# Another hand-written order of the steady bodies in the third phase of a five-layer fused kernel

## The chip, the cores and the metric

One Trainium2 chip, one core. The metric is the time of one execution on the device in microseconds, and the median over the runs is compared. Times below are from one profiled execution and from three timed runs of the kernel before.

## The reference, cut to what matters

Images and text become tokens of width 256 (`C`), and four residual layers follow. The third phase of the kernel computes the last two, a delta-rule attention and a router over eight experts:

```python
proj = normed @ w_qkvb + b_qkvb
q, k, v, beta_pre = jnp.split(proj, 4, axis=-1)
beta = jax.nn.sigmoid(beta_pre)
...
def step(S, inp):
    q_t, k_t, v_t, beta_t = inp
    retrieval = jnp.einsum('bhij,bhj->bhi', S, k_t)
    S = S + jnp.einsum('bhi,bhj->bhij', beta_t * (v_t - retrieval), k_t)
    o_t = jnp.einsum('bhij,bhj->bhi', S, q_t)
    return (S, o_t)
_, out_t = lax.scan(step, S0, (q, k, v, beta))
...
return x + scan_out @ w_out + b_out
...
probs = jax.nn.softmax(logits, axis=-1)
weights = jnp.max(probs, axis=-1)
top1 = jnp.argmax(probs, axis=-1)
y_all = jnp.einsum('bsd,eod->bseo', x, expert_w) + expert_b
```

`step` is sequential: each of the 165 tokens needs the state `S` of the one before. All else works on whole chunks of tokens.

## The kernel before, in words

Three phases run one after the other: `phase_tokens` (embedding and the first layer), `phase_experts` (the expert layer) and `phase_delta` (L1502 on). Only the third is touched. It cuts the tokens into 14 chunks of `CH` = 12 steps; a chunk is also three tiles (`NT3`) of 128 rows. The 128 partitions hold 32 batch rows times four groups of heads in the recurrence, and rows of tokens elsewhere.

The phase is a software pipeline. In one period, `body(n2, n1, c, p, r)` works on five chunks at a time: `c` is in the recurrence, `n2` and `n1` are the two chunks ahead (norms; then projection to q, k, v, beta), `p` is the one behind (output projection, second norm, logits) and `r` the one behind that (experts). `schedule(eng, body)` calls the body for each period: the first six are written out, then a loop of four turns with two periods each, then the last four. Every engine has a `body` of its own, a list of calls in the order in which it issues them, and engines wait for one another by semaphores alone. So the order within an engine is what is written there, and an instruction that waits holds up all that stand behind it on its engine.

VectorE runs the recurrence. `retrieve(c, t)` makes `mk` from the state and the keys (L2403), reduces it (L2405), scales it (L2407) and forms the outer product `ou` (L2408); `update(c, t)` subtracts that from the state `S` (L2415), once GpSimd's `times_q` of the step before has read the state. Between the steps stand `keys_sums` and `keys_end` (L2422 to L2430) for `n1`, and `router_a` and `router_b` (L2440 to L2455) for `r`.

GpSimd computes the output of each step: `times_q(c, t)` multiplies state and query after update t (`d_mq`, L1774), `halves(c, t)` adds the halves of it (`d_fold`, L1786). Among them stand `add_base(p)` (L1796, the residual sum, which needs all of `d_wo`), `means3` and `rstd3` for `p` (L1732; L1759 to L1765), `means1` and `rstd1` for `n2` (L1724; L1741 to L1750, with a power at L1745) and `beta_sum(n1)` (L1802).

TensorE sums the folded halves (`reduce`, L1967; `reduce(p, 2)` opens a period and needs `fold` of step 11), transposes (`turn_norm`, `turn_o`, `turn_d`, all L1846; `turn_pair`, L1935), projects (`project`, `project_out`, `logits`, all L1853) and multiplies the expert pairs (`multiply_pair`, L1949 to L1954).

ScalarE evacuates each of these (`reduced` L2229, `normed` L2109, `projected` L2117, `turned_o` L2158, `projected_out` L2165 which writes `d_wo`, `turned_d`, `turned_pair` L2210, `out_row` L2216 with a DMA issue), makes the norms (`norm_row` L2103, `norm_d` L2171, the sums and squares), weighs the expert inputs (`weigh_tile`, L2202, eight instructions) and prepares keys and betas (`key_squares`, `key_inverse`, `beta_logs`, `betas`) and one column per step (`value`, L2237). The output `O` of a chunk goes to `o_rows` by DMA and comes back transposed as `d_otm` before `turn_o`; the SyncE queue does this and isn't changed.

`late_body` replaces the body in the period where `p` is the last chunk, on TensorE and ScalarE; it isn't changed either.

Of the kernel before, what the change touches and what calls it, by code (L numbers as in the profile page):

```python
# [1501 lines left out]
def phase_delta(nc, A, K, s_turn, acc_rows, proj_rows, o_rows, out):  # L1502
# [5 lines left out]
    with ctx:  # L1508
# [200 lines left out]
        def _(pool):  # L1709
# [94 lines left out]
            def body(n2, n1, c, p, r):  # L1804
# [34 lines left out]
        def _(pe):  # L1839
# [170 lines left out]
            def body(n2, n1, c, p, r):  # L2010
# [20 lines left out]
                multiply_pair(r, 0, 0)  # L2031
                multiply_pair(r, 0, 1)
                turn_pair(r, 0, 3)
                multiply_pair(r, 0, 2)
                turn_pair(r, 1, 0)
                multiply_pair(r, 0, 3)
                turn_pair(r, 1, 1)
                reduce(c, 0)
                turn_pair(r, 1, 2)
# [12 lines left out]
                multiply_pair(r, 2, 0)  # L2052
                logits(p, 0)
                multiply_pair(r, 2, 1)
                logits(p, 1)
                turn_pair(r, 2, 3)
# [7 lines left out]
        def _(act):  # L2064
# [216 lines left out]
            def body(n2, n1, c, p, r):  # L2281
# [3 lines left out]
                value(c, 2)  # L2285
                exps(r)
# [7 lines left out]
                projected(n1, 0)  # L2294
                weigh_tile(r, 0)
                value(c, 4)
                turned_o(p, 0)
                normed(n1, 2)
                value(c, 5)
# [4 lines left out]
                value(c, 6)  # L2304
                projected(n1, 2)
                projected_out(p, 1)
                turned_o(p, 2)
                turned_pair(r, 0, 0)
                turned_weights(r)
                projected_out(p, 2)  # L2310
                sum_row3(p, 0)
                turned_pair(r, 0, 1)
                base_row(n1, 0)
                value(c, 7)
                turned_pair(r, 0, 2)
                value(c, 8)
                base_row(n1, 1)
                sum_row3(p, 1)
                turned_pair(r, 0, 3)
                sum_row3(p, 2)  # L2320
                key_squares(n1)
                turned_pair(r, 1, 0)
                squares3(p, 0)
                base_row(n1, 2)
                out_row(r, 0)
                squares3(p, 1)
# [3 lines left out]
                weigh_tile(r, 2)  # L2330
                sum_row(n2, 0)
                reduced(c, 0)
                turned_pair(r, 1, 2)
                value(c, 10)
                norm_d(p, 0)
                sum_row(n2, 1)
                norm_d(p, 1)
                sum_row(n2, 2)
                beta_logs(n1)
                squares1(n2, 0)  # L2340
                turned_pair(r, 1, 3)
                value(c, 11)
                reduced(c, 1)
                turned_d(p, 0)
                norm_d(p, 2)
                turned_d(p, 1)
                turned_pair(r, 2, 0)
                out_row(r, 1)
                turned_d(p, 2)
                squares1(n2, 1)  # L2350
                betas(n1)
                turned_pair(r, 2, 1)
# [205 lines left out]
```

## Time and profile before

| what | value |
|---|---|
| median of three runs | 2401.83 us (2399.64 to 2402.86) |
| the profiled execution's own time | 2402.5 us |
| its span | 2400.7 us |
| TensorE matmul, busy | 1986.2 us (83%) |
| VectorE, busy | 1643.5 us (68%) |
| ScalarE, busy | 1213.9 us (51%) |
| GpSimd, busy | 912.9 us (38%) |

The shares are over three phases. The recurrence of the third runs from 1291 us to 2280 us, and the rest of the span is its tail. In a timeline row stand the start, the duration, engine and line, operation, output and inputs with their shapes, how many instructions are merged, and in brackets the idle time just before and who ended it. A wait inside an instruction is part of its duration.

### The profile page before, as it was taken

To read this page: it belongs to the slowest core of one execution; us is meant where nothing else is said; L and a number is where in the kernel's file an instruction comes from. 1 tells how busy PE (TensorE), PEld (TensorE's weight loads), DVE (VectorE), ACT (ScalarE), POOL (GpSimd) and SP (SyncE) were. 2 spreads that over 40 slices of the span, in tenths; PEclk is the share of its full clock that TensorE was granted. 3 is DMA by queue.
4 is the path that set the end of the run, shared out by engine and by line. 5 is a ranking of instruction groups with operands and counts; after the bars stand their busy time and mean duration, and the time that the engine had idled before them with its cause. 6 is when DMAs were issued, how large, how long until landed. Compare 5 with 4: busy or idle time off the path is not lost. (4 is left out here: it accounts for less than half of the span.)

```text
span 2400.7 us, 27863 instructions
## 1 busy us (share of the span) xinstructions
PE 1986.2 (83%) x8174; PEld 1358.3 (57%) x8174; DVE 1643.5 (68%) x2144; ACT 1213.9 (51%) x2669; POOL 912.9 (38%) x625
## 2 busy tenths in 40 slices
PE   6799999999971199999954349898899898998788
PEld 3466666666640176777631236565666565666676
DVE  2788888888835631240005999999999998999900
ACT  1478787877740022122213236556566556566444
POOL 0000000000000134343223777777787777877710
PEclk7899999999995599999977679999999999999898
DMA  3000000000003022223112222221222221222000
GB/s 129 20 13 26 13 25 19 19 25 12 23 12 147 11 52 74 63 62 96 25 33 75 51 50 77 77 78 54 58 55 75 79 75 46 51 67 71 20 20 10
DMA packets 103624, 119.40 MB, mean 50 GB/s; under 512 B 34903, under 2 KB 93351, under 8 KB 101210
## 3 DMA queue, kind: packets, MB, share of 16 engines
q1 hardware_dynamic: 86534, 101.93, 14.7%
q0 software_dynamic: 11520, 10.85, 2.8%
q10 hardware_dynamic: 5460, 5.41, 0.8%
q8 instruction: 39, 0.64, 0.1%
q14 instruction: 71, 0.58, 0.1%
HBM read 68.60 MB, written 49.52 MB: 49 GB/s over the span
## 5 line engine op out<-in xcount | busy, mean ns | idle before, releaser
L1774 POOL TENSOR_TENSOR d_mq<-d_state,d_qkvb 128x1024 f32<-128x1024 f32 x165 | 389.4, 2360 | 192.9 <-DVE d_state L2415 190.3
L1954 PE MATMUL d_py<-c_wex,d_xt 128*128 128x256 f32 x1344 | 329.0, 389 | 0.9 <-ACT d_xt L2210 0.7
L1954 PEld LDWEIGHTS d_py<-c_wex,d_xt 128*128 128x128 f32 x1344 | 246.4, 192 | 48.0 <-issue 12.3
L1786 POOL TENSOR_TENSOR d_fold<-d_mq 128x512 f32<-128x512 f32 x165 | 236.4, 1433 | 23.0 <-POOL d_mq L1774 22.8
L2415 DVE TENSOR_TENSOR d_state<-d_state,d_outer 128x1024 f32<-128x1024 f32 x165 | 232.1, 1407 | 9.8 <-POOL d_mq L1774 3.8
L343 POOL COPY h<-imgs 128x148 f32 (+1 forms) x16 | 6.3, 399 | 604.1 <-DVE xh L909 585.4
L1967 PE MATMUL d_po<-d_fold,c_ident 128*128 128x256 f32 x672 | 175.5, 420 | 61.5 <-POOL d_fold L1786 61.5
L2405 DVE TENSOR_REDUCE d_pk<-d_mk 128x64 f32<-128x1088 f32 x165 | 213.7, 1295 | 15.5 <-DVE d_mk L2403 1.9
L2403 DVE TENSOR_TENSOR d_mk<-d_state,d_pk 128x1024 f32<-128x1024 f32 x165 | 201.1, 1219 | 10.8 <-issue 6.5
L2408 DVE TENSOR_TENSOR d_outer<-d_u,d_pk 128x1024 f32<-128x1024 f32 x165 | 201.4, 1220 | 5.7
L1967 PEld LDWEIGHTS d_po<-d_fold,c_ident 128*128 128x128 f32 x672 | 140.9, 215 | 88.8 <-POOL d_fold L1786 54.6
L1853 PE MATMUL d_pj<-c_wqkvb,d_nt 128*128 128x512 f32 x336 | 186.0, 680 | 0.0
L1273 PE MATMUL e_pd<-e_w,e_hid 128*110 128x256 f32 x768 | 177.9, 385 | 0.0
L1151 POOL DMA_INDIRECT e_gz<-z_rows,e_cidx x48 | 55.7, 1160 | 290.6 <-issue 249.3
L443 PE MATMUL ps<-ck,wck 128*128 128x330 f32 x512 | 157.1, 444 | 4.7 <-issue 2.6
L1162 POOL DMA_INDIRECT acc_rows<-e_oo,e_cidx x48 | 92.1, 1919 | 174.9 <-DVE e_oo L1424 140.9
L453 PE MATMUL ps<-hid,wcv 128*128 128x330 f32 x512 | 157.4, 440 | 0.0
L1273 PEld LDWEIGHTS e_pd<-e_w,e_hid 128*110 128x110 f32 x768 | 130.4, 175 | 44.1 <-issue 16.6
L1424 DVE TENSOR_SCALAR e_oo<-e_pd,e_ckept 110x256 f32<-110x256 f32 x48 | 23.2, 483 | 192.5 <-PE e_pd L1273 192.1
L1201 ACT ACTIVATE e_hid<-e_pu,e_w 128x330 f32<-128x330 f32 x128 | 68.7, 537 | 169.5 <-PE e_pu L1258 169.5
L1258 PE MATMUL e_pu<-e_yt,e_w 128*128 128x330 f32 x512 | 144.6, 443 | 0.0
L2202 ACT ACTIVATE d_xw<-d_dd,d_wm 128x256 f32<-128x256 f32 x336 | 138.1, 497 | 7.1 <-DVE d_wm L2455 7.1
(289 smaller groups left out, 3771.8 us busy)
## 6 DMA issues: line engine op xcount, KB each, us to landing
proj_rows<-d_pr SPq DMA_DIRECT2D x42, 512.0 KB, 2.6
d_qkvb<-proj_rows SPq DMA_DIRECT2D x56, 384.0 KB, 6.7
e_w<-in_w SPq DMA_DIRECT2D x8, 1028.0 KB
e_w<-in_w SPq DMA_DIRECT2D x8, 1024.0 KB
d_h<-acc_rows SPq DMA_DIRECT2D x42, 128.0 KB
o_rows<-d_o SPq DMA_DIRECT2D x56, 96.0 KB, 2.1
d_otm<-o_rows SPq DMA_DIRECT2D x42, 128.0 KB, 2.1
out_dram<-d_outb ACTq DMA_DIRECT2D x41, 128.0 KB
```

What stands on the lines that cost most here:

```text
L443: last = V.matmul(ps[:, UB + f % 2, 0:NP], wck[:, c, f * 128:(f + 1) * 128], compc(ck[k.par], c), start=c == 0, stop=c == CT - 1)
L453: last = V.matmul(ps[:, DB + m, 0:NP], wcv[:, f, m * 128:(m + 1) * 128], hid[:, f, :], start=f == 0, stop=f == FT - 1)
L1273: last = V.matmul(pd[0:ROWT, j, 0:C], hid[g][:, f, j * ROWT:(j + 1) * ROWT], w2[s][:, f, :], start=False, stop=f == FT - 1)
L1774: V.tensor_tensor(heads(mq[t % 2][:]), heads(S[:]), along_i(D[c.par][:, t, 0:HD]), ALU.mult).then_inc(s_mq, 1)
L1786: V.tensor_tensor(out, x[:, :, 0:DH // 2], x[:, :, DH // 2:], ALU.add).then_inc(s_fold, 1)
L1853: last = V.matmul(out, x[:, c, :], w[:, c, :], start=False, stop=c == CT - 1)
L1954: last = V.matmul(py[:, 0:C], xt[q % 2][:, n // CT, c, :], wex[:, c, e * C:(e + 1) * C], start=False, stop=q == NQ - 1 and n == 2 * CT - 1)
L1967: last = V.matmul(po[:, 0:C], ident[:], x[:, :, j, :], start=j == 0, stop=j == DH // 2 - 1)
L2403: l_step.then(V.tensor_tensor(mk[t % 2][:, :, 0:DH].rearrange("p (h i) j -> p h i j", h=HH), heads(S[:]), along_i(k), ALU.mult))
L2405: V.tensor_reduce(rk, mk[t % 2][:], AX.X, ALU.add).then_inc(s_rk, 1)
L2408: l_step.then(V.tensor_tensor(heads(ou[:]), u[:].rearrange("p (h i) -> p h i", h=HH).unsqueeze(3).broadcast_to([128, HH, DH, DH]), along_i ...
L2415: V.tensor_tensor(S[:], S[:], ou[:], ALU.subtract).then_inc(s_st, 1)
```

## The change

In each engine's steady body the calls are written in another order; no call is added, dropped or altered. On VectorE `router_a` and `keys_sums` move behind the next `retrieve`.

```diff
@@ -1813,25 +1813,25 @@
                 times_q(c, 4)
                 add_base(p)
                 halves(c, 4)
+                means3(p)
                 times_q(c, 5)
                 halves(c, 5)
-                means3(p)
                 times_q(c, 6)
                 halves(c, 6)
                 times_q(c, 7)
+                rstd3(p)
                 halves(c, 7)
-                rstd3(p)
                 times_q(c, 8)
-                means1(n2)
                 halves(c, 8)
                 times_q(c, 9)
-                beta_sum(n1)
                 halves(c, 9)
                 times_q(c, 10)
+                means1(n2)
+                beta_sum(n1)
                 halves(c, 10)
-                rstd1(n2)
                 times_q(c, 11)
                 halves(c, 11)
+                rstd1(n2)
...
@@ -2018,42 +2018,42 @@
                 turn_o(p, 0)
                 project(n1, 1)
+                turn_o(p, 1)
                 project_out(p, 0)
-                turn_o(p, 1)
+                turn_o(p, 2)
                 project(n1, 2)
                 project_out(p, 1)
-                turn_o(p, 2)
...
                 multiply_pair(r, 1, 1)
+                turn_pair(r, 2, 0)
                 turn_d(p, 0)
-                turn_pair(r, 2, 0)
-                reduce(c, 1)
                 multiply_pair(r, 1, 2)
                 turn_d(p, 1)
+                multiply_pair(r, 1, 3)
                 turn_pair(r, 2, 1)
-                multiply_pair(r, 1, 3)
+                reduce(c, 1)
                 turn_pair(r, 2, 2)
+                multiply_pair(r, 2, 0)
                 turn_d(p, 2)
-                multiply_pair(r, 2, 0)
...
@@ -2282,78 +2282,78 @@
-                value(c, 2)
-                exps(r)
                 norm_row(n1, 0)
                 norm_row(n1, 1)
                 reduced(p, 2)
                 normed(n1, 0)
+                exps(r)
+                value(c, 2)
+                value(c, 3)
+                normed(n1, 1)
                 norm_row(n1, 2)
-                normed(n1, 1)
-                value(c, 3)
                 projected(n1, 0)
...
                 projected(n1, 1)
+                weigh_tile(r, 1)
                 projected_out(p, 0)
                 turned_o(p, 1)
-                weigh_tile(r, 1)
...
                 sum_row3(p, 0)
-                turned_pair(r, 0, 1)
+                sum_row3(p, 1)
+                sum_row3(p, 2)
+                turned_pair(r, 0, 2)
+                turned_pair(r, 0, 3)
+                squares3(p, 0)
...
+                out_row(r, 1)
+                key_inverse(n1)
+                turned_pair(r, 2, 0)
+                beta_logs(n1)
...
@@ -2458,8 +2458,8 @@
                 retrieve(c, 0)
                 update(c, 0)
+                retrieve(c, 1)
                 router_a(r)
-                retrieve(c, 1)
                 update(c, 1)
                 router_b(r)
                 retrieve(c, 2)
@@ -2474,8 +2474,8 @@
                 retrieve(c, 7)
                 update(c, 7)
+                retrieve(c, 8)
                 keys_sums(n1)
-                retrieve(c, 8)
                 update(c, 8)
```

GpSimd, the end of a period, before (`d_mq` and `d_fold` with their buffer's number; the first row stands within step 9):

```order
L1802 TENSOR_TENSOR d_bab<-d_bab,d_bneg 128x768
L1786 TENSOR_TENSOR d_fold1<-d_mq1 128x64x8
L1774 TENSOR_TENSOR d_mq0<-d_state,d_qkvb1 128x1024
L1786 TENSOR_TENSOR d_fold1<-d_mq0 128x64x8
L1741 TENSOR_SCALAR d_rs1<-d_sq1 128x3
L1742 TENSOR_SCALAR d_rs1<-d_sq1 128x3
L1745 TENSOR_TENSOR d_rs1<-d_rs1,d_negh 128x6
L1749 TENSOR_SCALAR d_onep<-d_rs1 128x3
L1750 TENSOR_TENSOR d_shift1<-d_rs1,d_mean1 128x6
L1774 TENSOR_TENSOR d_mq1<-d_state,d_qkvb1 128x1024
L1786 TENSOR_TENSOR d_fold1<-d_mq1 128x64x8
```

and now, from step 10:

```order
L1774 TENSOR_TENSOR d_mq0<-d_state,d_qkvb1 128x1024
L1724 TENSOR_SCALAR d_mean1<-d_sums1 128x3
L1802 TENSOR_TENSOR d_bab<-d_bab,d_bneg 128x768
L1786 TENSOR_TENSOR d_fold1<-d_mq0 128x64x8
L1774 TENSOR_TENSOR d_mq1<-d_state,d_qkvb1 128x1024
L1786 TENSOR_TENSOR d_fold1<-d_mq1 128x64x8
L1741 TENSOR_SCALAR d_rs1<-d_sq1 128x3
L1742 TENSOR_SCALAR d_rs1<-d_sq1 128x3
L1745 TENSOR_TENSOR d_rs1<-d_rs1,d_negh 128x6
L1749 TENSOR_SCALAR d_onep<-d_rs1 128x3
L1750 TENSOR_TENSOR d_shift1<-d_rs1,d_mean1 128x6
```

`beta_sum` (L1802) moved from step 9 to step 10, behind `means1` (L1724), and `rstd1` (L1741 to L1750) from ahead of the last step's `d_mq` to behind its `d_fold`.

TensorE, the middle of a period, before, from the first multiplication of the second tile's experts (`d_h`, `c_eb`) on:

```order
L1949 MATMUL d_py<-d_h,c_ident 128x256
L1950 MATMUL d_py<-c_eb,d_wt 128x256
L1954 MATMUL d_py<-c_wex,d_xt 128x256 x4
L1935 MATMUL d_pj<-c_ident,d_xw 128x128 x4
L1954 MATMUL d_py<-c_wex,d_xt 128x256 x4
L1846 MATMUL d_pt<-c_ident,d_dd 128x128 x2
L1935 MATMUL d_pj<-c_ident,d_xw 128x128 x4
L1967 MATMUL d_po<-d_fold,c_ident 128x256 x8
```

and now:

```order
L1949 MATMUL d_py<-d_h,c_ident 128x256
L1950 MATMUL d_py<-c_eb,d_wt 128x256
L1954 MATMUL d_py<-c_wex,d_xt 128x256 x4
L1935 MATMUL d_pj<-c_ident,d_xw 128x128 x4
L1954 MATMUL d_py<-c_wex,d_xt 128x256 x4
L1935 MATMUL d_pj<-c_ident,d_xw 128x128 x4
L1846 MATMUL d_pt<-c_ident,d_dd 128x128 x2
L1954 MATMUL d_py<-c_wex,d_xt 128x256 x4
L1846 MATMUL d_pt<-c_ident,d_dd 128x128 x2
L1954 MATMUL d_py<-c_wex,d_xt 128x256 x4
```

The first transposes of `d_dd` (`turn_d`) now stand behind a `turn_pair` and not ahead of it, and the reduction of `d_fold` two expert multiplications later.

## Rows read from the trace of the kernel before

**Rows 1.** By line, VectorE, 1290 to 2290 us: xcount | busy us, mean ns | idle us before

```profile
L2415 DVE TENSOR_TENSOR d_state<-d_state,d_outer 128x1024 f32<-128x1024 f32 x165 | 232.1, 1407 | 9.8 <-POOL d_mq L1774 3.8
...
L2408 DVE TENSOR_TENSOR d_outer<-d_u,d_pk 128x1024 f32<-128x1024 f32 x165 | 201.4, 1220 | 5.7
```

**Rows 2.** Busy us (instructions) of one period: PE, PEld, DVE, ACT, POOL; clock, DMA share, GB/s

```profile
1791.32:1864.42 73.10, 66.59 (x291) 46.52 (x292) 68.97 (x73) 44.51 (x116) 55.53 (x37) 0.95 0.25 65
```

**Rows 3.** Timeline of VectorE, one period: start us, us, what [idle before <-releaser]

```profile
1789.28 1.77 DVE L2415 TENSOR_TENSOR d_state<-d_state,d_outer 128x1024 f32<-128x1024 f32 x1
...
1796.50 1.84 DVE L2415 TENSOR_TENSOR d_state<-d_state,d_outer 128x1024 f32<-128x1024 f32 x1
...
1802.96 1.23 DVE L2415 TENSOR_TENSOR d_state<-d_state,d_outer 128x1024 f32<-128x1024 f32 x1
...
1820.85 1.23 DVE L2415 TENSOR_TENSOR d_state<-d_state,d_outer 128x1024 f32<-128x1024 f32 x1
...
1826.30 2.54 DVE L2415 TENSOR_TENSOR d_state<-d_state,d_outer 128x1024 f32<-128x1024 f32 x1
...
1833.06 1.77 DVE L2415 TENSOR_TENSOR d_state<-d_state,d_outer 128x1024 f32<-128x1024 f32 x1
```

**Rows 4.** Timeline of GpSimd, the same period

```profile
1791.54 1.35 POOL L1745 TENSOR_TENSOR d_rs<-d_rs,d_negh 128x6 f32<-128x6 f32 x1 [0.18 <-POOL d_rs L1742]
...
1793.45 2.35 POOL L1774 TENSOR_TENSOR d_mq<-d_state,d_qkvb 128x1024 f32<-128x1024 f32 x1
1795.99 1.28 POOL L1786 TENSOR_TENSOR d_fold<-d_mq 128x512 f32<-128x512 f32 x1 [0.18 <-POOL d_mq L1774]
...
1822.26 2.36 POOL L1774 TENSOR_TENSOR d_mq<-d_state,d_qkvb 128x1024 f32<-128x1024 f32 x1 [1.61 <-DVE d_state L2415]
1825.95 1.81 POOL L1796 TENSOR_TENSOR d_h<-d_wo,d_base 128x768 f32<-128x768 f32 x1 [1.33 <-ACT d_wo L2165]
1827.72 2.27 POOL L1786 TENSOR_TENSOR d_fold<-d_mq 128x512 f32<-128x512 f32 x1
1829.92 2.37 POOL L1774 TENSOR_TENSOR d_mq<-d_state,d_qkvb 128x1024 f32<-128x1024 f32 x1
1832.47 1.28 POOL L1786 TENSOR_TENSOR d_fold<-d_mq 128x512 f32<-128x512 f32 x1 [0.18 <-POOL d_mq L1774]
1833.86 1.06 POOL L1732 TENSOR_SCALAR d_mean<-d_sums 128x3 f32<-128x3 f32 x1
```

**Rows 5.** Timeline of TensorE, the same period and the last steady one

```profile
1797.40 3.72 PE L1967 MATMUL d_po<-d_fold,c_ident 128*128 128x256 f32 x16 [0.75 <-POOL d_fold L1786]
...
1809.01 0.44 PE L1846 MATMUL d_pt<-c_ident,d_otm 128*128 128x128 f32 x2 [1.97 <-DMA d_otm<-o_rows]
...
1847.75 0.66 PE L1846 MATMUL d_pt<-c_ident,d_dd 128*128 128x128 f32 x2 [3.05 <-ACT d_dd L2171]
...
2282.23 0.41 PE L1846 MATMUL d_pt<-c_ident,d_dd 128*128 128x128 f32 x2 [2.79 <-ACT d_dd L2171]
```

**Rows 6.** Timeline of ScalarE, start of the same period

```profile
1799.03 1.08 ACT L2103 ACTIVATE d_hn<-d_h,d_shift,d_rs 128x256 f32<-128x256 f32 x2
1801.15 0.38 ACT L2229 ACTIVATE d_o<-d_po 128x256 f32<-128x256 f32 x1 [1.04 <-PE d_po L1967]
```

**Rows 7.** Timelines of VectorE and GpSimd where the loops turn

```profile
1867.47 1.22 DVE L2403 TENSOR_TENSOR d_mk<-d_state,d_pk 128x1024 f32<-128x1024 f32 x1 [2.09 <-issue]
...
1873.16 2.35 POOL L1774 TENSOR_TENSOR d_mq<-d_state,d_qkvb 128x1024 f32<-128x1024 f32 x1 [2.81 <-DVE d_state L2415]
```

**Rows 8.** Timelines of GpSimd and VectorE in the second period

```profile
1392.59 1.81 POOL L1796 TENSOR_TENSOR d_h<-d_wo,d_base 128x768 f32<-128x768 f32 x1 [4.17 <-ACT d_wo L2165]
...
1398.03 1.23 DVE L2415 TENSOR_TENSOR d_state<-d_state,d_outer 128x1024 f32<-128x1024 f32 x1 [2.69 <-POOL d_mq L1774]
```

**Rows 9.** Timeline of VectorE before the first step

```profile
1289.98 0.21 DVE L2428 COPY d_pk<-d_inv 128x48 f32<-128x48 f32 x1 [7.45 <-ACT d_inv L2148]
```

**Rows 10.** TensorE in stretches of 3 us: busy us (instructions), granted clock, DMA share, GB/s

```profile
1848.00:1851.00 3.00, 3.00 (x11) 0.52 0.01 3
```

More of the change, by code:

```diff
@@ L2031, in body @@
                 multiply_pair(r, 0, 0)
+                turn_pair(r, 0, 3)
                 multiply_pair(r, 0, 1)
-                turn_pair(r, 0, 3)
+                turn_pair(r, 1, 0)
                 multiply_pair(r, 0, 2)
-                turn_pair(r, 1, 0)
+                turn_pair(r, 1, 1)
                 multiply_pair(r, 0, 3)
-                turn_pair(r, 1, 1)
+                turn_pair(r, 1, 2)
                 reduce(c, 0)
-                turn_pair(r, 1, 2)
                 multiply_pair(r, 1, 0)
@@ L2042, in body @@
                 multiply_pair(r, 1, 1)
+                turn_pair(r, 2, 0)
                 turn_d(p, 0)
-                turn_pair(r, 2, 0)
-                reduce(c, 1)
                 multiply_pair(r, 1, 2)
                 turn_d(p, 1)
+                multiply_pair(r, 1, 3)
                 turn_pair(r, 2, 1)
-                multiply_pair(r, 1, 3)
+                reduce(c, 1)
                 turn_pair(r, 2, 2)
+                multiply_pair(r, 2, 0)
                 turn_d(p, 2)
-                multiply_pair(r, 2, 0)
                 logits(p, 0)
+                turn_pair(r, 2, 3)
                 multiply_pair(r, 2, 1)
                 logits(p, 1)
-                turn_pair(r, 2, 3)
                 multiply_pair(r, 2, 2)
@@ L2290, in body @@
                 normed(n1, 0)
+                exps(r)
+                value(c, 2)
+                value(c, 3)
+                normed(n1, 1)
                 norm_row(n1, 2)
[L2292 to L2293 removed]
                 projected(n1, 0)
+                normed(n1, 2)
+                turned_o(p, 0)
                 weigh_tile(r, 0)
                 value(c, 4)
[L2297 to L2299 removed]
                 projected(n1, 1)
+                weigh_tile(r, 1)
                 projected_out(p, 0)
                 turned_o(p, 1)
[L2303 to L2304 removed]
+                value(c, 5)
                 projected(n1, 2)
@@ L2307, in body @@
                 turned_o(p, 2)
+                turned_weights(r)
                 turned_pair(r, 0, 0)
-                turned_weights(r)
                 projected_out(p, 2)
+                turned_pair(r, 0, 1)
+                value(c, 6)
                 sum_row3(p, 0)
-                turned_pair(r, 0, 1)
+                sum_row3(p, 1)
[3 more added lines that the diff above has]
+                squares3(p, 0)
+                value(c, 7)
                 base_row(n1, 0)
-                value(c, 7)
-                turned_pair(r, 0, 2)
+                key_squares(n1)
+                turned_pair(r, 1, 0)
+                squares3(p, 1)
                 value(c, 8)
                 base_row(n1, 1)
[L2318 to L2324, printed above, removed]
                 out_row(r, 0)
-                squares3(p, 1)
                 turned_pair(r, 1, 1)
@@ L2330, in body @@
                 weigh_tile(r, 2)
+                base_row(n1, 2)
+                turned_pair(r, 1, 2)
+                norm_d(p, 0)
+                turned_pair(r, 1, 3)
+                norm_d(p, 1)
                 sum_row(n2, 0)
+                sum_row(n2, 1)
                 reduced(c, 0)
-                turned_pair(r, 1, 2)
                 value(c, 10)
-                norm_d(p, 0)
-                sum_row(n2, 1)
-                norm_d(p, 1)
+                norm_d(p, 2)
+                turned_d(p, 0)
+                out_row(r, 1)
+                key_inverse(n1)
+                turned_pair(r, 2, 0)
+                beta_logs(n1)
+                value(c, 11)
+                value(n1, 0)
                 sum_row(n2, 2)
-                beta_logs(n1)
+                reduced(c, 1)
+                turned_d(p, 1)
+                turned_pair(r, 2, 1)
+                turned_d(p, 2)
                 squares1(n2, 0)
[L2341 to L2349, printed above, removed]
                 squares1(n2, 1)
+                turned_pair(r, 2, 2)
                 betas(n1)
-                turned_pair(r, 2, 1)
-                turned_pair(r, 2, 2)
                 squares1(n2, 2)
-                key_inverse(n1)
-                value(n1, 0)
                 value(n1, 1)
```

## The prediction

> **What bounds the kernel now.** The change touches only the third phase, so I read the time there, first by line [rows 1]. VectorE steps the recurrence 165 times. Its state update (L2415) is 128x1024 elements like the outer product (L2408), but it averages 1407 ns against 1220. Over 165 steps that is 232.1 - 201.4 = 30.7 us of stretch inside an instruction, and this is the largest thing that an order can win back. Next, one period of twelve steps [rows 2]: of 73.10 us VectorE is busy 68.97 and TensorE 66.59, so both are nearly full and either may end up as the bound.
>
> The steps of that period on VectorE [rows 3] show where it stretches. From the end of one update (1828.84) to the start of the next (1833.06) are 4.22 us of other VectorE work, and an undisturbed update takes 1.23. Four updates are longer: 1.77, 1.84, 2.54 and 1.77, that is 0.55 + 0.62 + 1.32 + 0.55 = 3.04 us. GpSimd's rows say why [rows 4]: each time one of its instructions is under way when the update starts, and the update ends about 1.08 us after that one (add_base ends at 1827.76, update 5 at 1828.84). It holds the other way too: fold(4), behind that update, takes 2.27 instead of 1.28. So the two exclude each other. This is the exclusive lock of the Trainium skill, page "SBUF — State Buffer", section "Who interferes with whom"; by that rule the trace agrees.
>
> After an update, GpSimd needs 0.18 + 2.36 (times_q) + 0.18 + 1.28 (halves) = 4.0 us of the 4.22. Any extra piece put there stretches the next update; only where VectorE has extra work of its own (keys_sums, routers, keys_end) is there room.
>
> TensorE waits for others in four places [rows 5]: 0.75 us for fold(11), 1.97 for o rows, 3.05 for norm_d behind rstd3, and in the last steady period 2.79 for the same. Its chain from fold(11) over the output projection to d_wo releases add_base, which arrived 1.33 us late [rows 4]. That is the 2.54 us update.
>
> **The change part by part**, for an ordinary period, in us after update 11 of the chunk before ends (1791.05).
>
> *beta_sum and means1 after times_q(10).* beta_sum adds 768 elements a partition, as add_base does: 1.81 [rows 4]. means1 is a 3-element operation; means3, the same, shows 1.06, most of it a wait for the update beside it, and the pieces of rstd1 (two of them fit between the power's end at 1792.89 and times_q at 1793.45) are some 0.25 each; I take 0.2. From the end of update 10: 0.18 + 2.36 + 0.2 + 1.81 is about 4.5; VectorE wants to start at 4.22; so 0.15 stretch instead of 0.55. fold(10) falls behind the update. times_q(11) starts 1.08 after it and fold(11) ends 4.9 after it, as behind update 5 in the old trace (1829.92 and 1833.75 against 1828.84). In the old order rstd1 stood ahead of times_q(11), and fold(11) ended at 6.22. Gain 0.4, and TensorE's chain is freed 1.3 earlier.
>
> *rstd1 last.* Its first two pieces fit before update 0, which starts at 5.45 and ends at 6.68. The power and what follows took 1.91 (1791.54 to 1793.45), and now come after it. So times_q(0) starts at 8.5 instead of 7.5, its fold ends 3.82 later at 12.3, and update 1, which wants to start 4.62 after update 0 (11.3), ends at 13.4: 0.9 stretch in place of update 0's 0.62. Had the power started first, it would hold update 0 by up to 1.35; that is the bad end, about 0.4 a period. Update 1 ended at 13.14 before.
>
> *The chain to d_wo.* norm_row(0) can start at 8.6 and norm_row(1) ends at about 9.7; the reduce on TensorE, 3.72 long, ends at 8.7. The evacuation of O, behind both norm_rows now (1.08 for the two [rows 6]), starts at 9.7 against 10.1. The DMAs behind it and TensorE's work up to d_wo are the same pieces, and weigh_tile(1), now ahead of projected_out(0), fits beside a projection. I take 0.4 earlier: add_base at 34.5 instead of 34.9, done at 36.3, update 5 ends at 37.4 against 37.79. Stretch 0.7 instead of 1.32. Bounds: add_base can't start before times_q(4) is done, so at most 0.7 more is won; and a chain that is 1 us later costs 1 us.
>
> *means3 before times_q(5).* GpSimd is already behind update 5 there, and means3 no longer hides beside an update: some 0.27 later, so update 6 stretches 0.82 instead of 0.55. ScalarE's three sums must be ready by then: three passes of a norm_row's size are about 1.6 us, and add_base ends 2.2 before the fold does. I cost the wait at nothing; if ScalarE is late, it is paid in full.
>
> *rstd3 before halves(7)*, with keys_sums moved behind retrieve(8). GpSimd's window before update 8 keeps its size, so VectorE pays nothing. norm_d comes about 2.4 earlier, and turn_d(0) stands one turn_pair later: TensorE's 3.05 wait goes. In an ordinary period that buys nothing directly: TensorE then waits longer for the next fold(11), in place of 0.75. router_a and keys_sums on VectorE are moved past one retrieve; same window again, more room for logits and squares.
>
> Sum of an ordinary period: 0.15 + 0.9 + 0.7 + 0.82 = 2.57 against 3.04: 0.5 us won. Eight periods have this pattern, some with less stretch at update 5: 4.0 us.
>
> *The others.* Three periods begin with the loops' turn: VectorE waits 2.09 us there, and GpSimd has 2.81 us of idle time before times_q(0) [rows 7]. rstd1 now falls into it. If GpSimd's own turn of the loop takes all of these 2.8, times_q(0) comes at about 10.4 and update 1 stretches some 0.7. I take 0, between 0.3 won and 0.7 lost each. The second period has VectorE waiting 2.69 for times_q(5), because add_base waited 4.17 for d_wo [rows 8]: freed 1.3 earlier, that gives 1.3. The first gives 0.4 at update 11, the last steady one costs 0.3 at update 6. The start of the recurrence waits for key_inverse, after betas [rows 9]; the two change places and beta_logs moves later: 0, within 1 us either way.
>
> *The tail.* In the last steady period TensorE is the bound from 2282.23 on. rstd3 comes 1.5 to 2.4 sooner, so 2.2 of its 2.79 wait goes and everything behind moves up. In the very last body out_row(1) with its DMA issue now stands ahead of turned_pair(2,0) with no reduce to cover it: the evacuation is 0.38, as that of O [rows 6], and the issue and the waits around it have no row here; I take 1.1 in all, between 0.4 and 2.1. Net 1.1.
>
> Sum: 4.0 + 0 + 1.3 + 0.4 - 0.3 + 0 + 1.1 = 6.5 us. The profiled execution took 2402.5 us (span 2400.7): 2396.0. The median of the runs is 0.7 below it, so **2395.3 us**.
>
> **Rivals.**
> 1. *The stretch only changes place* (no difference). Update and GpSimd exclude each other, and no operation is removed. My 0.5 is a difference of four small numbers, each good to 0.2 at best. For it: if d_wo isn't earlier, updates 1 and 6 grow by about what 11 and 0 lose. Then only the tail and the second period are left, 2 us: 2400.
> 2. *TensorE's clock* (slower). The row after the 3.05 wait shows a granted clock of 0.52, the level of 1.2 GHz [rows 10]; the engine had been idle before it. The new order moves that idle time to just ahead of the reduce that starts the chain to d_wo. If all of the reduce then runs at the lower level, its 3.72 becomes 7.4 and it ends at 12.4. ScalarE would have taken the result at 9.7, so the O rows, d_wo and add_base come up to 2.7 later than in my forecast, and update 5 stretches by as much; in nine periods 24 us, 2420. With the low level over a good half of it the delay is 1.5, 14 us in all: 2409, which I take as its price. It decides from a reduce that ends later than 9.7. Against it: one us of slack is there, and the reduce is the only heavy piece ahead of the O rows. The page "TensorE: Matmul & The Clock Gate", section "HAM oscillation — how this bites in real kernels", of the Trainium skill says that a wait repeated in every turn can make the clock fall in every turn; that is a rule against this change, and by that rule [rows 10] agree for the old place.
> 3. *The chain comes free* (more gain). If d_wo gets 1 us earlier, the rest of update 5's stretch goes, 0.7 in nine periods: 2389.
>
> **How the numbers follow.** Forecast (2391 to 2398): 0.45. Rival 1 (2397 to 2403): 0.27. Rival 2, with a late ScalarE in the same place: 0.18, 2402 to 2420. Rival 3: 0.10. A measurement here can tell about 0.2%, 4.8 us, from no change: faster means below 2397.0. Faster: most of the forecast and rival 3, 0.52. Within: rival 1 and what is left of the forecast, 0.32. Slower (above 2406.6): 0.16. The range of 8 in 10 goes from 2387 (rival 3, with the bad ends above not met) to 2406.
>
> **What would show it.** In the profile after: L2415's mean near 1380 ns; update 0 short and update 1 long; the update after add_base below 2 us in ordinary periods; L1774 after rstd1 starting 8.5 us into a period; TensorE's wait for d_dd near 0 and its wait for the fold at 2 to 3 us; periods of 72.6 us. I am wrong if periods stay at 73.1 or grow, if add_base still waits over 1 us for d_wo, or if means3 waits for the sums.

## The result, and the profile after

The changed kernel takes 2390.74 us in the median of five runs (2386.53 to 2393.91), the kernel before 2402.86 (2399.64 to 2404.70). The ratio is 0.995, with an interval of 0.9933 to 0.9967: faster by 0.5%. The profiled execution took 2388.85 us, its span is 2387.1, so 13.6 us less than before; the sum of the prediction had 6.5.

The groups by line on VectorE, to be set beside [rows 1]:

```profile
line engine op names shapes xcount | busy us, mean ns | idle before us <-releasers
L2415 DVE TENSOR_TENSOR d_state<-d_state,d_outer 128x1024 f32<-128x1024 f32 x165 | 219.5, 1331 | 11.6 <-POOL d_mq L1774 6.5
...
L2408 DVE TENSOR_TENSOR d_outer<-d_u,d_pk 128x1024 f32<-128x1024 f32 x165 | 201.3, 1220 | 5.7
```

The stretch in the updates is now 219.5 - 201.3 = 18.2 us; it was 30.7, so 12.5 less. Not all of that is won. From the first L2403 to the last L2430 VectorE is busy 870.0 us instead of 882.7, but the time between the two fell by only 9.9 us (937.6 to 927.7): it waits 2.7 us more. The other 3.7 of the 13.6 us lie ahead of the recurrence and in the tail. The forecast mean of L2415 was 1380 ns, the measured one is 1331.

The timeline of the period that answers to [rows 2 to 6] (it starts at 1787.82; start, duration, engine, line, in brackets the idle time before and its releaser):

```profile
start us, us, engine line op out<-in xcount [idle before <-releaser]
1787.82 0.96 DVE L2430 TENSOR_TENSOR d_pk<-d_qkvb,d_pk 128x768 f32<-128x768 f32 x1 [0.24 <-DVE d_pk L2428]
...
1792.35 3.72 PE L1967 MATMUL d_po<-d_fold,c_ident 128*128 128x256 f32 x16 [1.74 <-POOL d_fold L1786]
...
1792.94 1.35 POOL L1745 TENSOR_TENSOR d_rs<-d_rs,d_negh 128x6 f32<-128x6 f32 x1 [0.18 <-POOL d_rs L1742]
...
1793.00 1.23 DVE L2415 TENSOR_TENSOR d_state<-d_state,d_outer 128x1024 f32<-128x1024 f32 x1
...
1794.87 2.36 POOL L1774 TENSOR_TENSOR d_mq<-d_state,d_qkvb 128x1024 f32<-128x1024 f32 x1
...
1796.11 0.38 ACT L2229 ACTIVATE d_o<-d_po 128x256 f32<-128x256 f32 x1
...
1798.84 1.22 DVE L2415 TENSOR_TENSOR d_state<-d_state,d_outer 128x1024 f32<-128x1024 f32 x1
...
1803.78 0.44 PE L1846 MATMUL d_pt<-c_ident,d_otm 128*128 128x128 f32 x2 [1.79 <-DMA d_otm<-o_rows]
...
1820.78 1.81 POOL L1796 TENSOR_TENSOR d_h<-d_wo,d_base 128x768 f32<-128x768 f32 x1 [0.29 <-issue]
...
1822.16 1.52 DVE L2415 TENSOR_TENSOR d_state<-d_state,d_outer 128x1024 f32<-128x1024 f32 x1
...
1822.56 2.27 POOL L1786 TENSOR_TENSOR d_fold<-d_mq 128x512 f32<-128x512 f32 x1
```

Updates 0 and 1 (1793.00 and 1798.84) are both short, and update 5 (1822.16) has 0.3 of stretch where it had 1.32 [rows 3]. The power of rstd1 starts 0.06 us ahead of update 0 and takes 1.35, as it does alone; the update takes 1.23. Neither holds the other. In periods 2, 3 and 12, outside the loop, it is otherwise. The same two engines in period 12 (it starts at 2147.35):

```profile
2152.44 1.23 DVE L2415 TENSOR_TENSOR d_state<-d_state,d_outer 128x1024 f32<-128x1024 f32 x1
2152.68 2.20 POOL L1745 TENSOR_TENSOR d_rs<-d_rs,d_negh 128x6 f32<-128x6 f32 x1 [0.18 <-POOL d_rs L1742]
...
2158.00 1.27 POOL L1786 TENSOR_TENSOR d_fold<-d_mq 128x512 f32<-128x512 f32 x1 [0.18 <-POOL d_mq L1774]
2158.11 2.23 DVE L2415 TENSOR_TENSOR d_state<-d_state,d_outer 128x1024 f32<-128x1024 f32 x1
```

Here the update came first, the power waited for its end (2.20), and fold(0) then started 0.11 ahead of update 1 and stretched it by 1.0. This is the stretch that the prediction had for every period (0.9).

By stretches of time (a period goes from one start of L2430 to the next; I number them from 0, so the prediction's first and second are 0 and 1; gains in us):

| stretch | before | after | gain forecast | gain measured |
|---|---|---|---|---|
| up to the first L2403 | 1291.22 | 1290.10 | 0 | 1.1 |
| period 0, from there | 66.25 | 65.86 | 0.4 | 0.4 |
| period 1 | 71.38 | 70.98 | 1.3 | 0.4 |
| periods 2, 4 (written out; first of the loop) | 71.36, 73.01 | 72.27, 73.62 | 1.0 | -1.5 |
| periods 3, 12 | 71.81, 71.60 | 70.65, 70.43 | 1.0 | 2.3 |
| periods 5, 7, 9, 11 | 72.95, 73.10, 73.18, 72.91 | 71.00, 71.29, 71.02, 70.99 | 2.0 | 7.8 |
| periods 6, 8, 10 (the loop's turn) | 73.34, 73.26, 73.43 | 73.34, 73.07, 73.16 | 0 | 0.5 |
| period 13 and the tail | 171.9 | 169.3 | 0.8 | 2.6 |

So the four ordinary periods inside the loop (5, 7, 9, 11) gave four times what they were priced at, and two periods got slower.

Of the other signs that the prediction named, TensorE's wait for d_dd is gone in the ordinary periods, as forecast (3.05 before), and its wait for the fold is 1.74 us at most, where 2 to 3 were forecast. One sign of being wrong did come: add_base waits over 1 us for d_wo in periods 1, 2 and 4 (3.45, 1.80 and 1.96; before 4.17, 0.94 and 2.54).

### The profile page after: what moved, and what is told of

Read it like the earlier page. It is cut to its first block and busy times, and to the rows that moved or that the text cites. A ratio compares the mean times of both kernels' runs of the same rounds, so it can differ in the third digit from the quotient of the medians.

```text
span 2387.1 us, 27838 instructions
## 1 busy us (share of the span) xinstructions
PE 1970.9 (83%) x8174; PEld 1349.2 (57%) x8174; DVE 1630.9 (68%) x2144; ACT 1212.5 (51%) x2669; POOL 890.9 (37%) x625
## 3 DMA queue, kind: packets, MB, share of 16 engines
q10 hardware_dynamic: 5460, 5.41, 0.8%
## 5 line engine op out<-in xcount | busy, mean ns | idle before, releaser
L1954 PE MATMUL d_py<-c_wex,d_xt 128*128 128x256 f32 x1344 | 333.5, 393 | 12.5 <-ACT d_xt L2210 12.5
L2415 DVE TENSOR_TENSOR d_state<-d_state,d_outer 128x1024 f32<-128x1024 f32 x165 | 219.5, 1331 | 11.6 <-POOL d_mq L1774 6.5
L2403 DVE TENSOR_TENSOR d_mk<-d_state,d_pk 128x1024 f32<-128x1024 f32 x165 | 201.3, 1220 | 17.8 <-issue 6.7
L1967 PE MATMUL d_po<-d_fold,c_ident 128*128 128x256 f32 x672 | 165.2, 402 | 57.6 <-POOL d_fold L1786 56.9
L2408 DVE TENSOR_TENSOR d_outer<-d_u,d_pk 128x1024 f32<-128x1024 f32 x165 | 201.3, 1220 | 5.7
L1967 PEld LDWEIGHTS d_po<-d_fold,c_ident 128*128 128x128 f32 x672 | 133.3, 203 | 82.2 <-POOL d_fold L1786 50.2
L1853 PE MATMUL d_pj<-c_wqkvb,d_nt 128*128 128x512 f32 x336 | 176.8, 651 | 0.0
```

The source lines that it names most:

```text
L1853: last = V.matmul(out, x[:, c, :], w[:, c, :], start=False, stop=c == CT - 1)
L1954: last = V.matmul(py[:, 0:C], xt[q % 2][:, n // CT, c, :], wex[:, c, e * C:(e + 1) * C], start=False, stop=q == NQ - 1 and n == 2 * CT - 1)
L1967: last = V.matmul(po[:, 0:C], ident[:], x[:, :, j, :], start=j == 0, stop=j == DH // 2 - 1)
L2403: l_step.then(V.tensor_tensor(mk[t % 2][:, :, 0:DH].rearrange("p (h i) j -> p h i j", h=HH), heads(S[:]), along_i(k), ALU.mult))
L2408: l_step.then(V.tensor_tensor(heads(ou[:]), u[:].rearrange("p (h i) -> p h i", h=HH).unsqueeze(3).broadcast_to([128, HH, DH, DH]), along_i ...
L2415: V.tensor_tensor(S[:], S[:], ou[:], ALU.subtract).then_inc(s_st, 1)
```

## The experiments

Every ratio is to the kernel before on the same chip. All kernels are edits of the changed one, but for the one with GpSimd's order alone.

### The changed kernel again

No edit.

> The changed kernel itself, beside the other three on the same chip, for comparisons below 5 us. Both theories: 2387 to 2393, a ratio of 0.995 to the kernel before; where its executions differ, the difference should lie in the reduce ahead of the O rows (3.7 or over 5 us long) and in the wait of add_base for d_wo.

Measured: 2390.65 us (2382.37 to 2393.42), 0.9941 (0.9924 to 0.9957). In its profile one turn of the loop, period 8, takes 74.74 us instead of 73.07. The windows of TensorE there (us, busy and count, granted clock, DMA share, GB/s):

```profile
core 0: us, PE busy (x), PEclk, DMA share, GB/s
...
1855.00:1860.00 5.00, 2.86 (x17) 1.00 0.00 0
1860.00:1865.00 5.00, 5.00 (x16) 0.58 0.01 3
...
1875.00:1880.00 5.00, 4.82 (x7) 0.50 0.43 102
```

TensorE waited 2.14 us for a d_xt at 1857.70, then ran at a granted clock of 0.58, so mostly at the 1.2 GHz level (0.50). Its reduce started at 1867.15, 1.0 later than in the other turns, and after one more idle time the projection ran at 0.50. d_wo came late, add_base waited 2.75 for it, VectorE 1.93 for times_q. So one such wait costs this period 1.7 us, in the place that was expected. It isn't what makes the whole execution longer. The two profiled spans of this kernel are 2391.6 and 2387.1 us; of the 4.5 us between them 3.5 lie ahead of the first L2430 of the third phase (1286.75 and 1283.26), 0.7 between the first and the last L2430 and 0.3 in the tail.

### Who starts first: the power and update 0

```
+ V.tensor_scalar(rs1[:, 1, :], sq1[:], ...).then_inc(s_pv, 1)
+ pool.wait_ge(s_pv, k.of(2, 1))
  V.tensor_scalar(rs1[:, 1, :], sq1[:], ...)
```

> The changed kernel with one more small tensor_scalar and one more wait ahead of the power of rstd1, so that the power starts about 0.4 us later: 0.3 after update 0 in the four ordinary periods of the loop, instead of 0.06 ahead of it. Theory A (the power and the update settle it by who starts first; a power already under way neither holds the update nor waits for it): in those four periods the power takes 2.1 to 2.2 us instead of 1.35, times_q(0) comes at +8.7 instead of +7.5, update 1 stretches by 1.0 and update 5 by 0.5 to 1.0 again; 1.8 each, with 0.4 in each of the four periods where the power is late already, +8.5 us in all: about 2399. Theory B (the gain comes from the places alone): only the added 0.4 us shows, the power stays at 1.35, update 1 stretches by at most 0.1: 2391 to 2393.

Measured: 2397.11 us (2383.51 to 2400.25), 0.9975 (0.996 to 0.9989). The profiled execution was the fastest of twelve, so its periods are to be read and not its total; what the slower ones have more is not seen. An ordinary period of the loop:

```profile
1789.89 1.23 DVE L2418 TENSOR_TENSOR d_state<-d_state,d_outer 128x1024 f32<-128x1024 f32 x1
1790.22 2.11 POOL L1748 TENSOR_TENSOR d_rs<-d_rs,d_negh 128x6 f32<-128x6 f32 x1 [0.18 <-POOL d_rs L1745]
1795.74 2.03 DVE L2418 TENSOR_TENSOR d_state<-d_state,d_outer 128x1024 f32<-128x1024 f32 x1
```

Theory A holds for the power (2.11 behind the update) and for update 1 (0.8 of stretch in all four). The four periods are 71.8 to 72.2 us, 0.8 to 0.9 longer, 3.4 in all. So of the 7.8 us that they won, 3.4 hang on the power's start; the rest is read from rows, and no run takes it away alone. The rest of A's 1.8, more stretch at update 5, did not come: as update 1 is late, update 5 is too. And in period 12 update 1 got *short*: the later GpSimd started fold(0) at 2158.64, 0.14 behind it, and the period took 69.62 us instead of 70.43. Neither theory had that.

```
  times_q(c, 11)
+ variances1(n2)      # the two tensor_scalars of rstd1
  halves(c, 11)
  rstd1(n2)
```

> The changed kernel with the two tensor_scalars of rstd1 moved ahead of halves(11), the power and the rest stay last. The power starts some 0.45 us earlier, so ahead of update 0 in the written-out periods too. Theory A (who starts first): in the written-out periods 2, 3, 4 and 12 the power takes 1.35 instead of 2.2 to 2.4 and update 1 no longer stretches by 1.0; the fold(11) is 0.2 later, which costs nothing; 4 us won, about 2387. Theory B (the power is held by any update beside it, or the 1.35 of the loop has another cause): the power stays at about 2, at most 1 us is won, 2390 to 2391.

Measured: 2390.32 us (2387.12 to 2393.30), 0.9953 (0.9936 to 0.9971). Period 12:

```profile
2156.39 1.36 POOL L1748 TENSOR_TENSOR d_rs<-d_rs,d_negh 128x6 f32<-128x6 f32 x1
2156.48 1.23 DVE L2419 TENSOR_TENSOR d_state<-d_state,d_outer 128x1024 f32<-128x1024 f32 x1
```

The power starts 0.09 ahead, takes 1.36, and the period is 69.44 us instead of 70.43: theory A for the mechanism. But the total is that of the change. What the written-out periods won, ordinary ones gave back (71.72, 72.61, 72.64; only the fourth is at 71.00), against A's claim that a fold(11) 0.2 later costs nothing. TensorE then waits 2.18 for it, and its reduce is of two lengths. Windows of TensorE round the reduce in period 7 and in period 11:

```profile
core 0: us, PE busy (x), PEclk, DMA share, GB/s
1792.00:1797.50 5.50, 5.42 (x18) 0.69 0.07 22
...
2085.30:2089.10 3.80, 3.75 (x18) 1.00 0.09 31
```

At a clock of 0.69 the reduce ends 10.4 us into the period and the period takes 72.6; at 1.00 it ends at 8.7 and it takes 71.0. This is the mechanism of rival 2, but the 1.6 us aren't the reduce's alone. The projection behind d_otm ran low too in periods 7 and 9 (3.07 and 3.38 us instead of 1.98). Period 5 has that alone, with a reduce of 3.72 and a projection of 3.05, and takes 71.72. Nor does the length of the wait decide it alone: at the start of period 13 TensorE waits 2.46 us for the fold both here and in the changed kernel, and the reduce behind it takes 5.41 here and 3.72 there. In the ordinary periods of the changed kernel the wait is at most 1.74, and the reduce has no such length.

### Who starts first: fold(0) and update 1

```
  times_q(c, 0)
+ pause(c)            # two memsets of one column and a wait for them
  halves(c, 0)
```

> The changed kernel with more work on GpSimd: two memsets of one column and a wait between times_q(0) and halves(0), so that fold(0) starts about 0.4 us later. Theory A (between GpSimd and the update the one that starts first runs, the other is held): in the written-out periods 2, 3 and 12 fold(0) started 0.1 ahead of update 1 and stretched it by 1.0; now it starts some 0.3 behind it, is itself held (2.2 instead of 1.27), and update 1 takes 1.22. These periods get 1 us shorter although GpSimd has more to do (69.5 to 70 in periods 3 and 12), looped periods stay at 71.0: 2387 to 2389. Theory B (what GpSimd has under way beside the update costs VectorE its time in either order): update 1 stretches by 1.0 to 1.4 as before, 2391 to 2393.

Measured: 2384.03 us (2377.95 to 2393.35), 0.9928 (0.9906 to 0.9950). Period 12:

```profile
2155.75 0.10 POOL L1793 MEMSET d_nap<- 128x1 f32 x1
2156.22 2.20 POOL L1788 TENSOR_TENSOR d_fold<-d_mq 128x512 f32<-128x512 f32 x1 [0.37 <-POOL d_nap L1793]
...
2156.07 1.22 DVE L2425 TENSOR_TENSOR d_state<-d_state,d_outer 128x1024 f32<-128x1024 f32 x1
```

Theory A for the mechanism, with a median 3 us below its range: fold(0) starts 0.15 behind the update and takes 2.20, the update 1.22, and the period takes 69.49 us instead of 70.46, although GpSimd does more. Period 3 takes 69.66 instead of 70.66, in another way: its times_q(0) comes 6.56 us into it and not 8.1, after an update 11 stretched by 0.95. Period 2 stays at 72.5, since its add_base waits 2.70 for d_wo, and the ordinary periods take 71.1 to 71.5: there fold(0) is ahead of update 1 as before, but now so near that it stretches it by 0.1 to 0.3. This kernel is the fastest of all; its lead over the change beside it is 6.6 us in the medians, but the two intervals overlap, and its periods account for some 2 of it.

### What rstd1, means1 and beta_sum are tied to

```
  halves(c, 10)
+ rstd1(n2)
  times_q(c, 11)
  halves(c, 11)
- rstd1(n2)
```

> The changed kernel with rstd1 back ahead of times_q(11), all else as changed. Theory A (the move of rstd1 carries the gain of the ordinary periods): update 0 stretches by 0.6 again, fold(11) ends 1.3 later, the O rows and d_wo with it, update 5 stretches by 0.7 to 1.3 again; ordinary periods of 72.5 to 73.0, 6 to 9 us in all: 2397 to 2400. Theory B (the order on TensorE and ScalarE frees the chain to d_wo by itself): update 0 costs 0.6 in six periods, update 5 stays short; 2393 to 2395.

Measured: 2430.01 us (2427.47 to 2439.59), 1.013 (1.0107 to 1.0153). Neither theory. A period of the loop on TensorE:

```profile
1893.70 5.40 PE L1967 MATMUL d_po<-d_fold,c_ident 128*128 128x256 f32 x16 [4.34 <-POOL d_fold L1786]
```

rstd1 itself waits for nothing. But means1 and beta_sum now stand ahead of halves(10), and with rstd1 ahead of times_q(11) both extra loads lie between the same two steps. In nearly all periods the reduce starts 7.5 to 8.5 us into the period; before it was 6.1, in the changed kernel mostly 4.5 to 4.8. Then it runs at the low clock for a part, 5.40 instead of 3.72, and ScalarE's exps, which now stand behind its evacuation, hold VectorE's router by up to 3.2 us.

```
  times_q(c, 8)
+ means1(n2)
  halves(c, 8)
  times_q(c, 9)
+ beta_sum(n1)
  halves(c, 9)
  times_q(c, 10)
- means1(n2)
- beta_sum(n1)
```

> The changed kernel with means1 and beta_sum back behind times_q(8) and times_q(9), rstd1 stays last. Theory A (an instruction of GpSimd that starts ahead of the update holds it until its own end): beta_sum stretches update 10 or the halves behind it so that the update beside halves(9) is longer by some 0.55 instead of 0.17 in eleven periods, 4 us more: 2394 to 2396. Theory B (the stretch only changes place, the total of an ordinary period stays): 2390 to 2392.

Measured: 2475.84 us (2466.19 to 2481.98), 1.0303 (1.028 to 1.0325). Again neither:

```profile
1895.49 0.24 POOL L1724 TENSOR_SCALAR d_mean<-d_sums 128x3 f32<-128x3 f32 x1 [7.85 <-ACT d_unread L2075]
...
1899.46 2.75 DVE L2415 TENSOR_TENSOR d_state<-d_state,d_outer 128x1024 f32<-128x1024 f32 x1 [4.39 <-POOL d_mq L1774]
```

means1 waits 7.85 us for sum_row, which ScalarE's new order makes later; halves(8) and times_q(9) are queued behind it, and VectorE waits 4.39 for times_q.

### The orders apart

The kernel before with GpSimd's new order alone:

> The kernel before with GpSimd's new order alone. Theory A (GpSimd's order carries the gain by itself): updates as in the profile of the changed kernel, 2391 to 2396. Theory B (the three orders belong together): the old ScalarE order has squares1(n2, 0) 10 us ahead of the place where GpSimd's new order gives means1, so ScalarE stands still in every period, the evacuations and value(11) behind it come late, VectorE waits for them; up to 9 us in each of twelve periods, 2440 to 2510.

Measured: 2530.37 us (2525.49 to 2531.83), 1.0524 (1.0501 to 1.0547): theory B, above its upper end. On ScalarE, in a period of the loop:

```profile
1925.49 0.51 ACT L2082 ACTIVATE d_unread<-d_h,d_mean 128x256 bf16<-128x256 f32 x1 [11.17 <-POOL d_mean L1724]
```

squares1 waits 11.17 us for means1, with the evacuations, the value of step 11 and key_inverse behind it.

The changed kernel with GpSimd's old order:

> The changed kernel with GpSimd's old order: the new orders of TensorE, ScalarE and VectorE alone. Theory A (TensorE's and ScalarE's orders free the chain to d_wo by themselves): update 0 stretches by 0.6, update 5 by less than before, 2393 to 2398. Theory B (they belong together): the new ScalarE order has squares1(n2, 2) at the end of the period, so rstd1 ahead of times_q(11) waits some 2 us for it, fold(11) ends near 8.2 us into the period instead of 6, TensorE idles over 4 us and its reduce then runs longer than 3.72; with exps behind it VectorE's router waits too: 2425 to 2440, as with rstd1 alone put back.

Measured: 2501.62 us (2498.22 to 2504.30), 1.0406 (1.0383 to 1.0428). Theory B in its kind, but 60 us above its numbers and for another reason: the wait is again that of means1.

```profile
1917.15 0.24 POOL L1724 TENSOR_SCALAR d_mean<-d_sums 128x3 f32<-128x3 f32 x1 [9.34 <-ACT d_unread L2075]
```

So either half of the change costs 100 to 130 us without the other. The gain can't be divided among the engines, and TensorE's and VectorE's new orders were never run alone.

### Three smaller parts

The head of ScalarE's and VectorE's bodies as before:

```
+ value(c, 2); exps(r)
  norm_row(n1, 0); norm_row(n1, 1); reduced(p, 2); normed(n1, 0)
- exps(r); value(c, 2)
...
+ router_a(r)
  retrieve(c, 1)
- router_a(r)
```

> The changed kernel with the head of ScalarE's body as before (value(2) and exps ahead of the norm_rows) and router_a ahead of retrieve(1) again, which belongs to it. Theory A (the earlier norm_rows free the chain to d_wo, as the prediction has it): O is evacuated 0.5 to 0.8 us later, d_wo too, update 5 stretches by 0.3 to 0.8 in the ordinary periods: 2393 to 2396. Theory B (add_base is at its floor behind times_q(4) with room to spare, rstd1's place alone did it): add_base still starts 32.7 us into the period, update 5 stays below 0.3, 2390 to 2392.

Measured: 2391.66 us (2389.06 to 2395.06), 0.995 (0.9937 to 0.9964): theory B for the total and for update 5, which stays below 0.3 of stretch in three of the four ordinary periods. O is evacuated 9.26 us into the ordinary period instead of 8.29, so A's delay is there, but the head need not be its cause: with the late power and the new head it was 9.26 too, and here the power is late as well. d_wo is ready at 31.8 and add_base starts at 33.5, behind times_q(4), not at the 32.7 of theory B. The small wait of 0.24 ahead of L2430 is gone here, and with it the start race turns: the power begins 0.16 behind update 0, takes 2.28, update 1 stretches by 0.83, and three of the four ordinary periods are 71.5.

means3 behind halves(5), as before:

> The changed kernel with means3 back behind halves(5), all else as changed. Theory A (means3 ahead of times_q(5) costs 0.27 at update 6 and, in periods 2 and 4, its wait of 0.4 to 0.5 for the sums): update 6 stretches by 0.55 instead of 0.77, 2.5 to 3.5 us won, 2387 to 2388.5. Theory B (ScalarE needs means3 that early for squares3, and norm_d, the bank of D and TensorE follow): ScalarE waits for means3, rstd3 comes later and holds times_q(8); nothing won or up to 5 us lost, 2391 to 2396.

Measured: 2388.64 us (2385.99 to 2392.54), 0.9946 (0.9929 to 0.9963). Update 6 stretches by 0.55 instead of 0.77 and ordinary periods take 70.8 instead of 71.0, as A has it; two turns of the loop had a late d_wo (73.6) and gave part of it back. The total can't be told from the change.

rstd3 behind halves(7), as before:

> The changed kernel with rstd3 back behind halves(7). Theory A (the sum's own reading: TensorE has room in the ordinary period, the wait for d_dd buys nothing there): the wait for d_dd is 2 to 3 us again, periods unchanged at 71.0, only the tail is 1.1 to 2.6 us longer: 2391.5 to 2394. Theory B (TensorE is a bound as well and its earlier idle time ahead of the reduce is what the chain to d_wo lives on): the reduce starts late, add_base waits over 1 us for d_wo and the periods grow by 1: over 2400.

Measured: 2391.32 us (2387.31 to 2396.14), 0.9951 (0.9933 to 0.9969). Ordinary periods stay at 71.0 to 71.3, from the first L2430 to the last are 934.1 us against 934.5: theory A. But the wait for d_dd came back only in part, 0 to 1.5 us in the ordinary periods where it expected 2 to 3. The tail is 174.2 us against 169.3. In the profile of the change VectorE waits twice for the last logits:

```profile
2287.15 0.18 DVE L2440 TENSOR_REDUCE d_pk<-d_lgt 128x3 f32<-128x24 f32 x1 [17.61 <-ACT d_lgt L2182]
...
2337.72 0.19 DVE L2440 TENSOR_REDUCE d_pk<-d_lgt 128x3 f32<-128x24 f32 x1 [46.27 <-ACT d_lgt L2182]
```

Before these were 20.34 and 47.35, with rstd3 put back 21.25 and 47.28. So rstd3's move takes 3.6 us from the first wait. In the eight profiles of kernels here below 2400 us that keep the move, that wait is 17.6 to 18.8. The whole tail is less certain: by these two profiles the move takes 4.9 from it and the rest of the new order costs it 2.3, but in those eight the tail goes from 164.5 to 169.6 us.

A version out of the readings, means3 back and the early tensor_scalars in the written-out periods only:

> A version that the runs point to: the changed kernel with means3 back behind halves(5), and in the periods written out (not in the loop) the two tensor_scalars of rstd1 ahead of halves(11). Theory A (means3 gives 0.2 in each period, the earlier power 1 us in each written-out period where it started behind the update): periods 2, 3 and 4 each 0.5 to 1 shorter, update 6 at 0.55: 2385 to 2388, below the changed kernel by 3 to 5. Theory B (what is won in one period is lost in the next by the wait for d_wo, and the scatter of the executions hides the rest): 2388 to 2391.

Measured: 2387.87 us (2382.54 to 2391.34), 0.9933 (0.9918 to 0.9949). The periods that it aims at took 73.35, 70.78 and 70.81 (2, 3, 4), ordinary ones 70.8: the power starts ahead of update 0 in all three and update 1 is short there. Against the change beside it (72.25, 70.66 and 71.92) only period 4 won, though. In period 2 add_base waited 2.87 for d_wo, and in period 3 update 11 was stretched by 0.95. The median is 2.8 us below the change beside it in the medians, which the scatter hides.

## Why the prediction came out as it did

The sign and the range held, and the stretch did go where VectorE and GpSimd exclude each other. The terms of the sum did not hold: the median lies 4.6 us below the forecast of 2395.3 and just below its band. And 3.4 us of the gain came from a place where the prediction had a small loss. In its order:

*beta_sum and means1 after times_q(10).* Right. Update 11 stretches by 0.16 to 0.18 in the loop; 0.15 was forecast. Not seen: that ScalarE's new order makes this place necessary (7.85 us of wait without it).

*rstd1 last.* The term that failed: 0.9 of stretch at update 1. It holds where the update starts first (1.0 in periods 2, 3, 12, and 0.93 in 4), but in the four ordinary periods of the loop it is 0. I had the power "come after" update 0 and named as the other possibility that it would hold the update by up to 1.35. It did neither: the power started 0.06 ahead and both ran at full speed. So times_q(0) came 7.5 us after the end of update 11 and not 8.5. The case that I named the bad end was the good one, since the prediction read the exclusion as one of whole instructions.

*The chain to d_wo, 0.4 earlier.* Mis-sized. O was evacuated 8.29 us into the period in three of the four (9.55 in period 9) instead of 9.83 [rows 6], 1.5 earlier, of which 1.0 hangs on the power (9.26 where the power is late). With the head of ScalarE put back, d_wo was still ready at 31.8 against 34.1 before, though O was only 0.6 earlier. The rest is TensorE. Its project behind the wait for d_otm took 3.61 us before (granted clock 0.61), 2.91 to 3.61 in the four ordinary periods, and 1.98 in three of the four new ones. I had "the same pieces" there and no term for the clock. So update 5 was stretched by 0 to 0.3, not by 0.7. The 0.3 is period 7, where that project took 3.41 again; in the repeat two of the four were like it (3.46 and 3.61), with 0.3 of stretch each. So the clock there is worth 0.3 a period, and the larger part of the error is how early O comes. In effect the prediction's rival 3 came true in these periods.

*means3.* Right: 0.77 against 0.82, and undone it gives 0.55. The wait for ScalarE's sums, costed at nothing, appeared where add_base is late, in periods 2 and 4 (0.40 and 0.47).

*rstd3.* Right for the ordinary period, where it buys nothing. In the tail mis-sized, as far as two profiles can say: 4.9 where I had 2.2, and the cost against it 2.3 where I had 1.1.

*Loop's turn.* 0 was forecast, 0.15 measured for each.

*The second period, 1.3.* Wrong, 0.4, and period 2 lost 0.9. fold(11) did come 1.3 sooner in both, and O was evacuated 2.4 and 0.5 earlier, but d_wo came only 0.7 earlier in period 1 and 1.2 later in period 2. What took it back is the clock of the projections behind d_otm. In period 2, changed kernel:

```profile
1445.60 2.95 PE L1853 MATMUL d_pj<-c_wqkvb,d_nt 128*128 128x512 f32 x4
...
1449.02 2.40 PE L1853 MATMUL d_pj<-c_wqkvb,d_nt 128*128 128x512 f32 x4
```

Before, both took 1.98; in period 1 it is 3.31 and 2.04 against the same. In period 2 add_base waited 1.80 for d_wo, and VectorE 1.91 for times_q. With the head of ScalarE put back both are 1.98 again, d_wo comes 1.7 sooner and the period takes 70.78 us. They are so with the early power and with rstd3 back too (71.38 and 71.05), and the repeat of the change has 2.69, 2.66 and 72.25; so it looks like chance and not like the head. The reduce doesn't decide it: ahead of it TensorE idles 8.88 us and it takes 6.01 us in the changed kernel, 5.89 with the head put back. So this is a fall of TensorE's clock as in rival 2, but behind the O rows, where the prediction had "the same pieces". The late reduce that rival 2 describes did not occur in the ordinary periods, though it lies near: with the early power it came in two of the three that waited 2.18. The price of 1.5 us a period was near: 1.6 us there, a slow projection included.

*The start.* 1.1 us earlier, but in the kernels here whose third phase starts alike the first L2430 lies anywhere from 1280.8 to 1287.1. So 1.1 is within the scatter of the phases before, and can't be called an effect of the change.

Rival 1 fell: the stretch did not only change place, 12.5 us of it went, against 2.7 more of waiting.

Two errors of size cancelled in part, and that the total is as near as it is owes something to luck: ordinary periods gave 5.8 more than forecast, periods 1, 2 and 4 took back 3.4. Period 4 took 71.92 us in the repeat of the changed kernel, with a first projection of 1.98 instead of 3.19, so its loss is scatter as well. What stays open is the pause's lead of 6.6 us. In the two profiles it is 10.3, of which 5.5 lie ahead of the first L2430, where the pause isn't at work, 1.8 in the periods and 3.1 in the tail. Open too is the tail with rstd3 back, which is 4.9 longer in the profile while the medians differ by 0.6.

## What to carry to other kernels

Where two engines exclude each other, don't ask only whether two instructions overlap, but which starts first: under 0.3 us decide 1 us, and a small delay on the engine that has room can be a gain. Before costing a moved step alone, look for what the other engines' lists now deliver later: here each half of a consistent order costs eight to eleven times what the whole wins. And where a wait on TensorE moves, look at the granted clock of what follows on the path, in the old trace too: the old place had a price that leaves with it.

## What the runs showed of the hardware

Start of the GpSimd instruction against that of the update beside it (128x1024, both inputs in SBUF), and what the two took:

| GpSimd instruction | starts | it takes (alone) | the update takes (1.22) |
|---|---|---|---|
| power, 128x6 | 0.04 to 1.19 ahead | 1.35 to 1.36 (1.35) | 1.22 to 1.24 |
| power, 128x6 | 0.04 to 0.33 behind | 2.40 to 2.11 (1.35) | 1.22 to 1.23 |
| fold, 128x512 | 0.11 ahead | 1.27 (1.27) | 2.23 |
| fold, 128x512 | 0.15 behind | 2.20 (1.27) | 1.22 |

The first row holds for each of the 50 powers, in all the profiles here, that were under way when an update started.

That the order of starting decides who waits is also what the Trainium skill says, page "SBUF — State Buffer", section "Who interferes with whom"; by that the folds agree. The power doesn't fit the page's "for the whole instruction", which its section "SBUF: two separate sides" says of two inputs in SBUF too: under way first, it holds nothing, though it lasts 1.35 us. That it holds the update only while it reads its six elements would explain this; no run tests it.
